# New slot tables for an attention chain on eight cores

### What is the reference?

```python
x = L0(x, ctx)   # instance norms of x and ctx; Mn, Mm: 128x128 weights; softmax(Mn^T Mm), 512x512 per batch; values Ml; + x
x = L1(x, ctx)   # 32 query heads, 8 key heads of 16; out @ Wo + residual; layer norm
x = L2(x, ctx)   # 16 heads of 32; keys and values from layer_norm(ctx); x + tanh(gate) * out
x = L3(ctx, x)   # 16 heads of 32; keys and values from concat(ctx, x); + residual, rms norm, MLP 512 -> 2048 -> 512, + residual
```

### What does the change do?

Only constants change. `L0_NORMS` says in which slot a statistic or norm of the opening is made; `PLACED` in which slot PE makes a product; `SPLITS` in which slot a weight is rounded, and behind which product; `LO_PACE` how many low parts POOL may make in an even and in an odd slot of each session (the last pair is the opening's). `TURNED_BY_ACT` says for each session, the opening last, which of four consecutive tiles of turned probabilities ACT copies from PSUM; DVE copies the others. `KEPT_BY_ACT` names the products that ACT copies, `HI_BY_ACT` the pieces of weight that ACT rounds. `WEIGHED_AT` gives the slot of each weighted sum. `AHEAD` names products made ahead of the others of their slot, `LATE` those copied a slot later, `CLEARED_AT` the slots in which POOL clears value buffers. Cut here are most rows of `PLACED` and the old `SPLITS`.

```diff
-L0_NORMS = {-2: [("stats", 1, 0), ("stats", 1, 1)], -1: [("norm", 1, 0), ("norm", 1, 1), ("stats", 2, 0), ("stats", 2, 1)],
-            3: [("norm_by_dve", 2, 1), ("norm", 2, 0), ("stats", 3, 0)], 4: [("stats", 3, 1)], 6: [("norm_by_dve", 3, 0), ("norm", 3, 1)]}
+L0_NORMS = {-2: [("stats", 1, 0), ("stats", 1, 1)], -1: [("norm", 1, 0), ("stats", 2, 0)], 0: [("stats", 2, 1), ("norm", 1, 1)],
+            3: [("norm", 2, 0), ("stats", 3, 0)], 4: [("norm_by_dve", 2, 1), ("stats", 3, 1)], 5: [("norm_by_dve", 3, 0)], 6: [("norm", 3, 1)]}
...
-PLACED = [(-1, -1, ("Mm", -1, 0)), (-1, -1, ("Mn", -1, 0)), (-1, 1, ("Mm", -1, 1)), (-1, 1, ("Mn", -1, 1)), (-1, 2, ("V", -1, 0)),
-          (-1, 6, ("Mn", -1, 2)), (-1, 6, ("Mm", -1, 2)), (-1, 7, ("Mm", -1, 3)), (-1, 7, ("Mn", -1, 3)), (-1, 8, ("V", -1, 1)),
-          (-1, 13, ("k", 0, 0)), (-1, 13, ("x", 0, 0)), (-1, 13, ("V", -1, 2)), (-1, 14, ("x", 0, 1)), (-1, 15, ("q", 0, 0)),
-          (-1, 15, ("q", 0, 3)), (-1, 15, ("q", 0, 1)), (-1, 15, ("q", 0, 2)), (-1, 15, ("V", -1, 3)), (0, 1, ("v", 0, 1, 0)),
-          (0, 2, ("v", 0, 0, 0)), (0, 4, ("x", 1, 0)), (0, 4, ("x", 1, 1)), (0, 6, ("q", 1, 0)), (0, 9, ("q", 1, 1)), (0, 9, ("k", 1, 0)),
...
-SPLITS = [(-1, 5, ("kv1", 0), None), (-1, 9, ("ctx", 0), None), (-1, 11, ("q1", 0), None), (-1, 13, ("q1", 1), None), (-1, 14, ("o1", 0), None),
...
+PLACED = [(-1, -1, ("Mm", -1, 0)), (-1, 1, ("Mm", -1, 1)), (-1, -1, ("Mn", -1, 0)), (-1, 1, ("Mn", -1, 1)), (-1, 2, ("V", -1, 0)),
+          (-1, 6, ("Mn", -1, 2)), (-1, 6, ("Mm", -1, 2)), (-1, 7, ("Mm", -1, 3)), (-1, 9, ("V", -1, 1)), (-1, 7, ("Mn", -1, 3)),
+          (-1, 13, ("k", 0, 0)), (-1, 14, ("x", 0, 0)), (-1, 13, ("V", -1, 2)), (-1, 14, ("x", 0, 1)), (-1, 15, ("q", 0, 0)),
+          (-1, 15, ("q", 0, 1)), (-1, 15, ("q", 0, 2)), (-1, 15, ("q", 0, 3)), (-1, 15, ("V", -1, 3)), (0, 1, ("v", 0, 1, 0)),
+          (0, 2, ("v", 0, 0, 0)), (0, 4, ("x", 1, 1)), (0, 4, ("x", 1, 0)), (0, 6, ("q", 1, 0)), (0, 8, ("v", 1, 1, 0)), (0, 10, ("k", 1, 0)),
...
+SPLITS = [(-1, 6, ("kv1", 0), None), (-1, 10, ("ctx", 0), None), (-1, 11, ("q1", 0), None), (-1, 13, ("q1", 1), None), (-1, 14, ("o1", 0), None),
           (-1, 14, ("o1", 1), None), (0, 3, ("ctx", 1), ("v", 0, 0, 0)), (0, 4, ("k2", 0), None), (0, 8, ("k2", 1), None),
-          (0, 10, ("v2", 0), ("v", 1, 0, 0)), (0, 12, ("v2", 1), ("v", 1, 0, 0)), (0, 15, ("q2", 0), ("q", 1, 3)), (1, 4, ("q2", 1), ("q", 1, 3)),
-          (2, 1, ("k3", 0), ("k", 3, 1)), (2, 2, ("k3", 1), ("k", 3, 1)), (2, 4, ("o2", 0), ("o", 1, 1)), (2, 5, ("o2", 1), ("o", 1, 1)),
-          (2, 6, ("ctx", 4), ("v", 3, 1, 0)), (2, 7, ("v3", 0), ("v", 3, 1, 0)), (3, 1, ("v3", 1), ("v", 3, 1, 0)), (3, 2, ("q3", 0), ("q", 3, 0)),
-          (3, 3, ("q3", 1), ("q", 3, 0)), (3, 5, ("ctx", 5), ("v", 4, 0, 0)), (4, 9, ("o3", 0), ("o", 3, 1)), (4, 10, ("o3", 1), ("o", 3, 1)),
-          (4, 13, ("up0", 0), ("k", 5, 2, 1)), (4, 13, ("up0", 1), ("k", 5, 2, 1)), (5, 4, ("up1", 0), ("q", 5, 1)),
-          (5, 7, ("up1", 1), ("q", 5, 1)), (5, 13, ("down0", 0), ("v", 5, 1, 1)), (5, 18, ("down0", 1), ("v", 5, 1, 1))]
-
-LO_PACE = [(1, 3), (4, 2), (4, 4), (1, 2), (2, 4), (1, 0), (1, 4)]
-
-TURNED_BY_ACT = [[True, False, True, True], [True, False, False, True], [False, False, True, True], [False, True, False, False],
-                 [True, True, False, True], [True, False, True, False], [True, True, True, True]]
-
-KEPT_BY_ACT = {("k", 2, 0), ("k", 2, 2), ("k", 2, 3), ("k", 3, 0), ("k", 3, 1), ("k", 3, 2), ("k", 3, 3), ("k", 4, 0, 1), ("k", 4, 1, 1),
-               ("k", 4, 3, 1), ("k", 5, 0, 0), ("k", 5, 1, 1), ("k", 5, 2, 0), ("k", 5, 3, 0), ("k", 5, 3, 1), ("q", 1, 0), ("q", 1, 2),
-               ("q", 2, 0), ("q", 2, 2), ("q", 3, 0), ("q", 3, 2), ("q", 4, 1), ("q", 4, 2), ("q", 4, 3), ("q", 5, 0), ("q", 5, 3), ("v", 2, 0, 0),
-               ("v", 3, 0, 0)}
-
-WEIGHED_AT = [-9, -4, -1, 4, 8, 12, 17, 20, 24, 29, 32, 35, 40, 43, 48, 53, 56, 61, 65, 68, 72, 76, 79, 84]
-
-HI_BY_ACT = {("ctx", 1), ("ctx", 4), ("ctx", 5), ("down0", 0), ("k2", 0), ("o1", 1), ("o2", 0), ("o2", 1), ("o3", 0), ("o3", 1), ("q2", 0),
-             ("q2", 1), ("q3", 0), ("q3", 1), ("up0", 0), ("up1", 0), ("up1", 1), ("v2", 0), ("v2", 1), ("v3", 1)}
-
-AHEAD = {("Mm", -1, 0), ("Mn", -1, 0), ("Mn", -1, 2), ("k", 2, 2), ("k", 4, 0, 0), ("k", 4, 0, 1), ("k", 4, 1, 1), ("k", 5, 0, 0), ("o", 3, 0),
-         ("o", 5, 1), ("q", 0, 0), ("q", 0, 3), ("q", 3, 1), ("q", 4, 1), ("q", 5, 0), ("u", 0), ("u", 2), ("u", 3), ("v", 0, 0, 0),
-         ("v", 0, 1, 0), ("v", 4, 1, 0), ("v", 4, 1, 1), ("v", 5, 0, 0), ("v", 5, 0, 1)}
-
-CLEARED_AT = (0, 5)
+          (0, 10, ("v2", 0), ("v", 1, 0, 0)), (0, 12, ("v2", 1), ("v", 1, 0, 0)), (0, 15, ("q2", 0), ("q", 1, 3)), (1, 5, ("q2", 1), ("q", 1, 3)),
+          (2, 2, ("k3", 0), ("k", 3, 0)), (2, 3, ("k3", 1), ("k", 3, 0)), (2, 4, ("o2", 0), ("o", 1, 1)), (2, 5, ("o2", 1), ("o", 1, 1)),
+          (2, 6, ("ctx", 4), ("v", 3, 0, 0)), (2, 7, ("v3", 0), ("v", 3, 0, 0)), (3, 1, ("v3", 1), ("v", 3, 0, 0)),
+          (3, 1, ("q3", 0), ("q", 3, 3)), (3, 2, ("q3", 1), ("q", 3, 3)), (4, 1, ("ctx", 5), ("v", 4, 0, 0)), (4, 10, ("o3", 0), ("o", 3, 1)),
+          (4, 10, ("o3", 1), ("o", 3, 1)), (4, 13, ("up0", 0), ("k", 5, 2, 1)), (4, 13, ("up0", 1), ("k", 5, 2, 1)),
+          (5, 4, ("up1", 0), ("q", 5, 1)), (5, 7, ("up1", 1), ("q", 5, 1)), (5, 16, ("down0", 0), ("v", 5, 1, 1)),
+          (5, 21, ("down0", 1), ("v", 5, 1, 1))]
+
+LO_PACE = [(1, 5), (4, 2), (4, 4), (1, 2), (4, 6), (2, 1), (2, 6)]
+
+TURNED_BY_ACT = [[False, True, True, True], [True, False, False, True], [True, False, False, True], [True, False, False, False],
+                 [True, True, True, True], [True, True, True, True], [True, True, True, True]]
+
+KEPT_BY_ACT = {("k", 2, 0), ("k", 2, 1), ("k", 2, 3), ("k", 3, 0), ("k", 3, 1), ("k", 3, 2), ("k", 4, 0, 0), ("k", 4, 0, 1), ("k", 4, 1, 0),
+               ("k", 4, 1, 1), ("k", 4, 2, 1), ("k", 4, 3, 0), ("k", 4, 3, 1), ("k", 5, 1, 0), ("k", 5, 2, 1), ("q", 1, 0), ("q", 1, 2),
+               ("q", 2, 2), ("q", 2, 3), ("q", 3, 1), ("q", 4, 0), ("q", 4, 1), ("q", 4, 3), ("q", 5, 0), ("v", 2, 0, 0), ("v", 3, 1, 0)}
+
+WEIGHED_AT = [-9, -4, -1, 4, 8, 12, 16, 20, 24, 28, 32, 35, 40, 43, 48, 52, 56, 61, 65, 68, 72, 76, 79, 84]
+
+HI_BY_ACT = {("ctx", 0), ("ctx", 1), ("ctx", 4), ("ctx", 5), ("k2", 0), ("o1", 1), ("o2", 0), ("o2", 1), ("o3", 0), ("q1", 0), ("q2", 0),
+             ("q2", 1), ("q3", 0), ("up0", 1), ("up1", 0), ("v2", 0)}
+
+AHEAD = {("Mm", -1, 0), ("Mm", -1, 1), ("Mn", -1, 1), ("Mn", -1, 2), ("k", 3, 1), ("k", 4, 0, 0), ("k", 4, 0, 1), ("k", 4, 1, 1), ("k", 4, 2, 1),
+         ("k", 5, 0, 0), ("k", 5, 0, 1), ("k", 5, 2, 0), ("k", 5, 3, 0), ("k", 5, 3, 1), ("o", 3, 0), ("o", 5, 1), ("q", 0, 0), ("q", 1, 0),
+         ("q", 4, 1), ("u", 0), ("u", 1), ("u", 3), ("v", 0, 0, 0), ("v", 0, 1, 0), ("v", 4, 0, 1), ("v", 4, 1, 1), ("v", 5, 0, 0), ("x", 0, 1)}
+
+CLEARED_AT = (0, 8)
 
 SPINS = {"fold": 12, "Mm": 0, "Mn": 2, "high": 0}
 
-LATE = set()
+LATE = {("k", 4, 3, 1), ("q", 4, 3), ("v", 3, 1, 0), ("v", 5, 1, 1)}
 
 RESIDUAL_LEAD = 2
```

### Where does the old version spend its time?

One profiled execution on the slowest core, in us unless ns is written; L12 is line 12 of the kernel. 1 busy time (PEld: TensorE's weight loads), 2 busy tenths in 40 slices (PEclk: granted clock), 3 DMA queues, 4 the chain that ended last, 5 costly groups with the idle time before them and its releaser, 6 DMA issues.

```text
span 399.5 us, 9187 instructions; the slowest of 8 cores (395.0 to 399.5 us)
## 1 busy us (share of the span) xinstructions
PE 383.2 (96%) x3192; PEld 323.0 (81%) x3192; DVE 261.9 (66%) x1029; ACT 229.8 (58%) x762; POOL 241.4 (60%) x221
## 2 busy tenths in 40 slices
PE   7899999799998998999999999989999999999996
PEld 6566797598887997798898889978779998888885
DVE  4878638997989688656434744776882799951302
ACT  2687619989888967759436657677572531201100
POOL 2496965979875539878314429787776955850000
PEclk9999989999999999999999999999999999899999
DMA  7814354121401001533301001120212032400002
GB/s 196 258 9 132 106 137 129 68 94 54 160 2 54 2 2 54 183 109 108 105 2 53 2 2 54 60 100 3 81 54 97 9 107 105 159 0 0 2 0 105
DMA packets 9661, 29.57 MB, mean 74 GB/s; under 512 B 1168, under 2 KB 1552, under 8 KB 9616
## 3 DMA queue, kind: packets, MB, share of 16 engines
q1 hardware_dynamic: 9472, 28.97, 22.6%
q10 hardware_dynamic: 144, 0.02, 0.1%
HBM read 27.94 MB, written 1.05 MB: 73 GB/s over the span
## 4 chain that ended last, share of the span: by engine, by line
PE 80%; POOL 6%; DVE 5%; issue 4%; ACT 3%; DVEq 0%; ACTq 0%; POOLq 0%
PE t_mm L72 15%; PE t_mm L74 14%; PE t_mm L73 14%; PE t_mm L842 9%; PE t_sc L832 4%; PE t_o L852 3%; POOL t_probs L1312 3%; PE t_sc L72 3%; PE t_sc L74 3%; PE t_sc L73 3%; POOL w_lo L165 3%; PE t_o L886 3%; PE t_mm L772 2%; ACT t_probs L1011 2%; DVE t_masked L1155 1%
## 5 line engine op out<-in xcount | busy, mean ns | idle before, releaser
L1312 POOL TENSOR_TENSOR t_probs<-t_probs,t_recip 128x512 f32<-128x512 f32 x96 | 103.3, 1081 | 62.2 <-DVE t_recip L1162 61.6
L165 POOL TENSOR_TENSOR w_lo<-stage,w_hi 128x512 fp32r<-128x512 f32 x74 | 100.7, 1383 | 26.1 <-DVE w_hi L158 19.4
L1011 ACT ACTIVATE t_probs<-t_masked,t_neg_max 128x128 f32<-128x128 f32 (+1 forms) x256 | 106.4, 423 | 6.6 <-DVE t_neg_max L1155 4.2
L1155 DVE CUSTOM_DVE_ANT_0 t_masked<-t_sc,mask 128x128 f32<-128x128 f32 (+1 forms) x256 | 67.2, 319 | 7.8 <-issue 7.7
L72 PE MATMUL t_mm<-turned_hi,w_hi 128*128 128x256 f32 x232 | 68.7, 296 | 0.7 <-DVE turned_lo L1100 0.7
L74 PE MATMUL t_mm<-turned_hi,w_lo 128*128 128x256 f32 x232 | 65.9, 284 | 0.0
L73 PE MATMUL t_mm<-turned_lo,w_hi 128*128 128x256 f32 x232 | 65.9, 284 | 0.0
L842 PE MATMUL t_mm<-identity,t_probs 128*128 128x128 f32 x384 | 58.8, 279 | 6.7 <-POOL t_probs L1312 5.2
L842 PEld LDWEIGHTS t_mm<-identity,t_probs 128*128 128x128 f32 x384 | 43.3, 141 | 20.3 <-POOL t_probs L1312 11.4
L995 ACT ACTIVATE t_probsT<-t_mm 128x512 f32<-128x512 f32 x62 | 36.9, 596 | 33.2 <-PE t_mm L842 32.2
L1011 ACT ACTIVATION_READ_ACCUMULATOR t_probs<-t_masked,t_neg_max 128x1 f32 x256 | 50.0, 195 | 0.0
(11 more groups left out here) (165 smaller groups left out, 805.5 us busy)
## 6 DMA issues: line engine op xcount, KB each, us to landing
stage<-in_weights SPq DMA_DIRECT2D x37, 512.0 KB, 3.7
stage<-in_ctxT SPq DMA_DIRECT2D x4, 512.0 KB, 4.5
l_c_sb<-in_ctx SPq DMA_DIRECT2D x4, 256.0 KB, 6.6
x_cur<-in_x SPq DMA_DIRECT2D x4, 256.0 KB, 6.5
t_r<-in_ctx SPq DMA_DIRECT2D x2, 512.0 KB, 7.8
t_rows<-in_rows SPq DMA_DIRECT2D x1, 832.0 KB, 7.7
t_rows<-in_rows SPq DMA_DIRECT2D x1, 768.0 KB, 4.5
out<-t_probsT SPq DMA_DIRECT2D x3, 256.0 KB, 2.0
```

Of the source, the lines that this page charges most:

```text
L165: pool.tensor_tensor(lo, source(self.stage(n)), as_f32(hi), ALU.subtract).then_inc(self.lo_done, 1)
L1011: last = act.activation(probs[:, t % RING, cols], masked[:, t % RING, cols], ACT.Exp, scale=-1.0, bias=neg_max[:, t % RING, n:n + 1], accu ...
L1155: last = dve.tensor_tensor_reduce(out=masked[:, t % RING, cols], in0=sc[t % TOGETHER][:, cols], in1=mask, scale=-1.0, scalar=-MASKED, op0= ...
L1312: pool.tensor_tensor(p, p, recip[:, t % RING, 0:H].unsqueeze(2).to_broadcast([P, H, BANK // H]), ALU.mult).then_inc(scaled, 1)
```

### How fast was the old version?

| | |
|---|---|
| time, median of 3 | 398.19 us (398.08 to 398.21) |
| the profiled execution | 401.61 us |
| its span on the slowest core, core 0 | 399.5 us |
| spans of cores 0 to 3, of cores 4 to 7 (medians) | 399.2 us, 395.4 us |
| granted TensorE clock of these (medians) | 0.985, 1.000 |
| busy, core 0: PE, DVE, ACT, POOL | 383.2 us (96%), 261.9 us (66%), 229.8 us (58%), 241.4 us (60%) |

### What was expected?

PE was taken to bound the kernel; 398.2 us less 1.9 us of idle time, nothing in the MLP, gave 396.3 us. Allowing for a new wait, the likeliest time was 396.6 us, range 394.3 to 399.4 us.

### Did it help?

New time over old: 1.0119, so slower.

The changed kernel takes 402.77 us (median of 6 runs, 401.56 to 404.65) where the kernel before takes 398.24 us (6 runs beside it, 398.08 to 399.38): a ratio of 1.0119, 95% interval 1.0088 to 1.0149, slower by 4.5 us. In each run the time is the span of the slowest core plus 1.9 us (402.41 us beside a slowest core of 400.5 us), so the spans of the cores say where it comes from.

What follows compares the result with a forecast made beforehand.

Steps and rivals of the forecast that it cites:

- PE bounds the kernel, and only its idle time can be won: Whole kernel: the change adds and removes no product, so only PE's idle time, where layers' attention is dense, can be won.
- The new order wins back a fifth of the 9.5 us that PE is idle in four stretches, 1.9 us: Dense attention, PE idle 3.9, 1.7, 2.2 and 1.7 us: about 1.9 us won back, mostly before 188 us.
- A wait of PE is less than a misplaced low part of a weight, so the order decides: PE's ten waits for POOL's normalised probabilities, 5.2 us together, are 0.9 us at most; a low part takes 1.38 us.
- The copies given to ACT in session 5 fit into its free time: Last stretch, mostly session 5: eight more copies of turned probabilities, 4.8 us, fit into ACT's 13.5 us free.
- The strongest way to the other side: Session 5: ACT's added copies precede exponentials, delaying tiles to POOL and PE; half of 4.8 us shows, making 400.6 us.
- In the first stretch ACT loses the rounding of one weight piece and otherwise keeps its load: First of four stretches: ACT, busy 38.29 of 44 us, loses only the rounding of the second piece of v2.

### Why was the prediction wrong?

The main cause: the new tables let PE stand idle longer, and with its gaps closer together, in the opening and the sessions 0 to 2. Half of the 4.5 us is that idle time itself: the slowest core at full clock ended at 398.4 us, against 396.2 us in the kernel before. The other half is the clock: behind three such places (at about 73, 128 and 169 us) some cores fell to half of it, and the slowest core, always one of these, ended at 400.9 us, 2.5 us later.

Three kernels bear this out. With unused products in the three idle places 2 of 32 core spans had a lowered clock instead of 24 of 48, the slowest core ended at 399.0 us, and the kernel took 401.2 us, 1.6 us less than the changed one; a rough figure, as the intervals of the two ratios overlap. With the old tables up to session 0 the kernel took 402.2 us on the chip that ran the filled one, with 18 of 32 spans lowered, so the chip is not the reason. With the old tables up to session 2 it took 398.8 us, with 3 of 80 spans lowered. The last 0.6 us, from there to 398.2 us, belong to the late sessions and the MLP.

- "PE bounds the kernel, and only its idle time can be won": held. The same 3192 products, and the loss is in idle time and clock.
- "The new order wins back a fifth of the 9.5 us that PE is idle in four stretches, 1.9 us": this step failed, in sign. On a core at full clock the idle time of the four rose from 9.4 to 11.4 us. The fifth had no row behind it; it took for granted that tables made anew would be better ones. The rows gave only what could be won at most.
- "A wait of PE is less than a misplaced low part of a weight, so the order decides": right that order decides, but the new waits were not for POOL. PE's waits for normalised probabilities fell a little, from 5.6 to 5.4 us on a core at full clock, while those for the low parts of turned tiles rose from 0.7 to 3.1 us, 2.1 us in one piece. The diff had the entries: ACT given a copy that stands ahead of its exponentials, the two x transposes swapped, and the product that needs their low parts put ahead of a turned tile. Put alone into the kernel before, these three made the same gap of 2.12 us, and cores that were not held down ended at 397.5 us instead of 396.3.
- The clock was left out altogether. Between 60 and 82 us PE is idle for 3.3 us in the kernel before, with no gap over 1.0 us there, and no core fell to half clock; it is idle for 3.1 us in the changed one, with a gap of 2.1 us, and 4 of 8 cores fell. With the gap filled by unused products none fell in the profile. The sum reckoned each us of idle time as one us; on top of that a core lost about 0.5 us with one fall, 1.7 us with two and 4.0 us with three.
- "The copies given to ACT in session 5 fit into its free time": as a statement on these tables it held; PE's idle time from 262 to 306 us rose by 0.3 us only (1.5 to 1.8 us). The strongest way to the other side that was named, 2.4 us from these copies, was thus not what happened, though its 400.6 us lay nearer to the result than the forecast.
- "In the first stretch ACT loses the rounding of one weight piece and otherwise keeps its load": near enough on a core at full clock (40.0 us busy before, 38.3 us after) and no safeguard. With only the new choice of engines, in the old slots, the kernel took 411.4 us; with only the new slots 416.2 us; with both 402.8 us. The load of an engine does not tell what its order does.

The Trainium skill's page "TensorE: Matmul & The Clock Gate" says in "Part 1: The HAM clock gate" that the gate is set to half or full rate by how busy PE has been recently; by that rule the trace agrees, with PE busy for 3.46 of 6 us ahead of a stretch at 0.57, and for 5.59 of 6 us, with unused products put in, where it stayed at 1.00. The same section says that the monitor runs freely and is not reset when a kernel starts; four of eight cores falling behind the same wait of 2.1 us, and not the same cores in every run, fits that, though no run here shows the monitor itself.

What stays open: whether it is the length of a gap or how close the gaps stand that brings the clock down, as the long one (2.12 us) and the close ones (0.88 and 0.75 us) both did; how the idle time that was added before session 3 divides among the entries of the tables beyond the three tried, and how much time these three cost by themselves, as only spans could be read for them.

### What carries over to other kernels?

Where PE is the bound, look at where its gaps are long or stand close together, not only at their sum: between 60 and 82 us the kernel before had as much idle time in smaller pieces, and no core fell. Read the clock and span of every core: here half of the core spans had a fall, at least three of eight in each run, and the slowest core is the time. Tables of slots and tables of engines are one schedule; judge them together, and trust a new set only by a run.

### What did the runs show of the hardware?

- Stretches at 0.50 on a core: the median span was 398.0 us with none, 398.5 us with one, 399.7 us with two and 402.0 us with three, told by its mean clock.
- The clock fell to 0.50 behind a single gap of PE of 2.12 us, and also behind two of 0.88 and 0.75 us close together, and behind one of 1.14 us between 0.41 and 0.26 us.
- Thirty-one unused 128x128 products on PE took the core spans with a lowered clock from 24 of 48 to 2 of 32. The kernel took 401.2 us instead of 402.8, although they lengthened the span at full clock by 0.4 us.
- Repairing one of the three places, by taking the old tables for the opening and session 0, made a core at full clock 1.2 us faster and the kernel not faster beyond the spread of its runs (402.2 against 402.8 us).
